# Written sequences for two interleaved halves, and unread matmuls in their norms

## The edit

Three things change. Nearly every wait of the tail's generators gets a `yield 1` ahead of it, which is a finer step; `phase` runs on to the next `yield 0`, so that what comes ahead of the weave keeps its order. In the weave of the tail `follow` replaces `weave`: for each engine a written string of the letters a (half 0) and b (half 1) says which half gives its next step (273 letters for PE, 263 for ScalarE, 325 for VectorE, 192 for GpSimd). PE's function gets `keep_warm`: matmuls of ones by ones, 504 bf16 columns each, into a bank of the half that nothing reads before it is written again. Two stand ahead of the wait for the square in the norms 2 and 5 to 10, three ahead of the wait for rstd in the norms 2 to 10.

```diff
-        def weave(first, second, lag):
-            for _ in range(lag):
-                next(first)
+        def phase(gen):
+            while next(gen, 0):
+                pass
+        def weave(first, second):
             live = [first, second]
             while live:
                 live = [g for g in live if next(g, "end") != "end"]
+        def follow(halves, first, second):
+            for half in halves:
+                next(first if half == "a" else second, 0)
+        PE_HALVES = (
+            "bbaaabbabbabaabbababaababbbababbaabbababbaaababaaababbababbbaababbabbabaabbbbababbaabababaababababba"
...
+        def keep_warm(pe, bank, n):
+            for _ in range(n):
+                pe.matmul(bank[:, 8:512].rearrange("p (a c) -> p a c", a=4), ones_b[:, :],
+                          ones_b[:, 0:126].unsqueeze(1).to_broadcast([P, 4, 126]), start=True, stop=True)
         def norm_pe(pe, f, c, src, ready):
             if c not in (3, 4):
+                yield 1
                 pe.wait_ge(*ready)
...
             yield 0
+            if c > 1 and c not in (3, 4):
+                keep_warm(pe, bk(f, 1), 2)
             pe.wait_ge(*at("n_act", f, c, "square"))
...
             yield 0
+            if c > 1:
+                keep_warm(pe, bk(f, 1), 3)
             pe.wait_ge(*at("n_pool", f, c, "rstd"))
...
         def moe_pe(pe, f, ready):
             src = XA[:, fcols(f)]
+            yield 1
             pe.wait_ge(*ready)
...
-            weave(second(), first, 0)
+            follow(PE_HALVES, first, second())
...
-            weave(tail_act(act, 1), first, 0)
+            follow(ACT_HALVES, first, tail_act(act, 1))
...
-            weave(tail_dve(dve, 1), first, 0)
+            follow(DVE_HALVES, first, tail_dve(dve, 1))
...
-            weave(tail_pool(pool, 1), first, 0)
+            follow(POOL_HALVES, first, tail_pool(pool, 1))
```

More of the change, by code:

```diff
@@ L197, in weave @@
                 live = [g for g in live if next(g, "end") != "end"]
+        def follow(halves, first, second):
[3 more added lines that the diff above has]
+            "bbaaabbabbabaabbababaababbbababbaabbababbaaababaaababbababbbaababbabbabaabbbbababbaabababaababababba"
+            "bababaababbbabbbaabbaaabaabbabaababbabababbabaababbabaabababababbababbaabababababbabaabaabbbbaaabbab"
+            "baababbaaabbbbabbaaaabababaaababaabbababaabbabbabaabababaaaaabbbbababaabb"
+        )
+        ACT_HALVES = (
+            "bbbbabbbabbbababaaabbabaaaabbbbaabbaabbaabbabbababababbabbaaabababbaabbbaabaaababbbaabbabbbababbabba"
+            "aababbbaaabbabaabbaaabbaababbabbbabaabaabbabaababaaabbbaabaabbbabbaaababbbabaabbbaababaaabbbaaabbbbb"
+            "bbaaaaaaabababbaabababbabaabbbabaaabbaaaaabbaaabaabbbbabbabaabb"
+        )
+        DVE_HALVES = (
+            "babababbabaabbbabbbbabaaaaabbbabbbabaabbaaaaabaabbaabaabbbbbbbabbbbabbaaabaabbabbbaabaabbaababbababb"
+            "abaababaabaababbbabbbbbabababaaabbaaababbaabbaaabbbaabaabbbaabbabbaaabaabbbaabbaabbbabaaabbbbaabbaaa"
+            "bababbaabaabbbaaabbabbabbabbaaaabbbbaaababaaaabbbabaaabbabbbaaabbaabbaababbbbaaabaaaaaabbbbaabbbaaaa"
+            "aabbbababbabaaababbbbaabb"
+        )
+        POOL_HALVES = (
+            "abaaaaaabbbbbbababbaaaaaaabbaabaabbaabbabbbbbbabbbabbabbabbbaabbbabbbabbbbabaabaaabaabbaababbaabbbaa"
+            "baabbabababbaaaaaabbbabbaababbabbaababaababbabbbaaabbaabababbbaaabbaaaabbabaababbabbabbaabaa"
+        )
         def cent_bank(f, c):
@@ L1536, in closing_pe @@
             pe.wait_ge(s["centre_ready"], 1)
-            next(first)
+            phase(first)
             for i in range(2, 7):
@@ L1619, in _ @@
             norms = [norm_pe(pe, f, 0, xT, x_in) for f in range(2)]
-            next(norms[0])
-            next(norms[1])
+            phase(norms[0])
+            phase(norms[1])
             pe_item(pe, "T", 0, 0, PS[:, 4, :])
             pe_item(pe, "T", 1, 0, PS[:, 5, :])
-            next(norms[0])
+            phase(norms[0])
             pe_item(pe, "K", 0, 0, PS[:, 6, :])
-            next(norms[1])
+            phase(norms[1])
             pe_item(pe, "T", 2, 0, PS[:, 7, :])
-            next(norms[0])
+            phase(norms[0])
             pe_item(pe, "K", 1, 0, PS[:, 4, :])
-            next(norms[1])
+            phase(norms[1])
             pe_item(pe, "T", 3, 0, PS[:, 5, :])
@@ L1759, in _ @@
             pool.wait_ge(s["early_in"], 16)
-            weave(norm_pool(pool, 0, 0), norm_pool(pool, 1, 0), 0)
+            weave(norm_pool(pool, 0, 0), norm_pool(pool, 1, 0))
             pool_keys(pool, 0, 0, 0)
```

## The program it belongs to

```python
x = x + L0_xattn(layernorm(x), ctx)   # 16 heads of 8, softmax over 1601 context rows
x = x + L0_attn(layernorm(x))         # 16 heads, softmax over 64 tokens
x = x + L0_ffn(layernorm(x))          # rms norm, latent attention with rotation, rms norm, 2-of-8 experts
x = x + L1_xattn(ctx, layernorm(x))   # linear attention (softmax(K) V, then softmax(Q) A), squeeze MLPs, norms
x = x + L1_attn(layernorm(x))         # self attention with a sparse causal mask
x = x + L1_ffn(layernorm(x))          # int8-like quantisation, ternary weights, depthwise convolution
```

## Where the time went without the edit

| what | before |
|---|---|
| runs | 967.8 us median of 3 (958.81 to 968.1) |
| profiled execution, own time | 960.8 us |
| its span from first to last instruction | 958.9 us |
| PE busy | 852.9 us, 89% |
| DVE, ACT, POOL busy | 594.8, 433.3, 296.2 us |
| granted TensorE clock, mean over the span | 0.911 |
| chain that ended last, by engine | PE 72%, DVE 14%, ACT 8%, issue 3%, POOL 2% |

### One profiled run, no edit

How to read it: one execution, slowest core, us unless ns; L and a number is a source line. 1 busy time by engine, 2 the same in 40 slices (tenths; PEclk the granted TensorE clock), 3 DMA queues, 4 the chain that set the end, 5 groups by cost and what they waited for, 6 DMA issues and landing times.

```text
span 958.9 us, 24149 instructions
## 1 busy us (share of the span) xinstructions
PE 852.9 (89%) x10741; PEld 593.8 (62%) x10743; DVE 594.8 (62%) x1117; ACT 433.3 (45%) x599; POOL 296.2 (31%) x317
## 2 busy tenths in 40 slices
PE   8999999999999999999999786878998778978753
PEld 5577667767766776677677464746545567645642
DVE  4866766776677677667766635464586454354576
ACT  3556666565666566565656343204110122213343
POOL 4324523542453255235324234243001000042100
PEclk9999999999999999999999797778899687689865
DMA  8011011001101110110110000000000000000000
GB/s 323 1 37 36 3 36 36 31 7 37 36 1 36 37 36 3 36 36 2 36 36 2 2 1 1 3 1 3 1 0 1 1 1 1 1 1 2 2 1 22
DMA packets 4375, 21.26 MB, mean 22 GB/s; under 512 B 672, under 2 KB 1712, under 8 KB 4144
## 3 DMA queue, kind: packets, MB, share of 16 engines
q1 hardware_dynamic: 4272, 19.72, 5.7%
HBM read 19.19 MB, written 0.52 MB: 21 GB/s over the span
## 4 chain that ended last, share of the span: by engine, by line
PE 72%; DVE 14%; ACT 8%; issue 3%; POOL 2%; another core or an unknown queue 0%; DVEq 0%; ACTq 0%; POOLq 0%
PE PS L358 9%; PE PS L404 9%; PE PS L391 8%; PE PS L413 5%; PE PS L368 5%; PE PS L352 5%; PE PS L225 3%; ACT arena L443 3%; PE PS L386 2%; PE PS L681 2%; PE PS L1022 2%; PE PS L335 2%; PE PS L873 2%; DVE mx L481 2%; PE PS L422 1%
## 5 line engine op out<-in xcount | busy, mean ns | idle before, releaser
L481 DVE TENSOR_REDUCE mx<-PS 128x1 f32<-128x400 f32 (+1 forms) x480 | 252.0, 567 | 107.5 <-PE PS L368 103.6
L443 ACT ACTIVATE arena<-PS 128x2048 f32<-128x2048 f32 (+1 forms) x112 | 196.4, 1754 | 111.3 <-PE PS L391 111.3
L391 PE MATMUL PS<-Qz,kT 32*128 32x256 f32 (+1 forms) x1664 | 121.1, 376 | 0.0
L404 PE MATMUL PS<-arena 128*32 128x192 f32 (+3 forms) x3328 | 114.4, 277 | 0.1
L358 PE MATMUL PS<-early,arena 128*128 128x256 f32 (+1 forms) x416 | 112.6, 396 | 0.0
L404 PEld LDWEIGHTS PS<-arena 128*32 128x32 f32 (+1 forms) x3328 | 82.8, 110 | 41.7 <-issue 25.4
L391 PEld LDWEIGHTS PS<-Qz,kT 32*128 32x128 f32 (+1 forms) x1664 | 95.8, 182 | 1.4
L274 POOL TENSOR_TENSOR rstd<-rstd,vecs 128x4 f32<-128x4 f32 x22 | 22.7, 1038 | 238.3 <-DVE rstd L259 238.3
L368 PE MATMUL PS<-kTb,Qzb 32*128 32x400 bf16 (+1 forms) x480 | 89.8, 334 | 0.9 <-ACT arena L452 0.5
L358 PEld LDWEIGHTS PS<-early,arena 128*128 128x128 f32 (+1 forms) x416 | 69.5, 185 | 16.7 <-DVE mx L481 5.4
L532 POOL TENSOR_TENSOR arena<-arena 128x832 f32<-128x832 f32 (+2 forms) x48 | 56.8, 1183 | 20.6 <-ACT arena L463 18.1
(11 more groups left out here) (294 smaller groups left out, 1303.7 us busy)
## 6 DMA issues: line engine op xcount, KB each, us to landing
arena<-ctx_in SPq DMA_DIRECT2D x16, 768.0 KB
late<-late_in SPq DMA_DIRECT2D x1, 4941.0 KB, 18.3
early<-early_in SPq DMA_DIRECT2D x1, 960.0 KB, 5.2
arena<-ctx_in SPq DMA_DIRECT2D x16, 32.5 KB
out<-arena SPq DMA_DIRECT2D x2, 256.0 KB, 2.0
vecs<-vecs_in SPq DMA_DIRECT2D x1, 35.5 KB, 4.9
```

The lines of the kernel that those rows point to most:

```text
L391: mm = pe.matmul(PS[0:r, g, (t % 2) * 256:(t % 2) * 256 + 256], kT[mpar][h, t * P:t * P + r], Qz[mpar][h, :, :], start=False, stop=True, s ...
L404: mm = pe.matmul(PV[32 * g:32 * g + 32, c0:c1], VK[mpar][0:r, t, 40 * g + w0:40 * g + w0 + 32], p[0:r, g, (t % 2) * 256 + c0:(t % 2) * 256 ...
L443: act.activation(PR[(mpar + i) % 2][0:r, :, 0:256 * len(ts)], PS[0:r, 0:4, 0:256 * len(ts)], ACT.Exp).then_inc(s["exp_done"], 1)
L481: dve.tensor_reduce(mx[:, g, pair, chunk:chunk + 1], J[:, 0:c.stop - c.start], AX_X, ALU.max)\
```

## A guess before measuring

After about 625 us it took PE as the busiest engine, though not saturated. New work of 14 us, less 11 by the clock and 20 by the sequences, gave about -17 from 967.8: 951 us, range 925 to 980.

## Measured

Run time went down by 3.0%.

The kernel takes 937.97 us median (934.43 to 951.73, 4 runs) against 967.5 us before (958.81 to 968.1, 4 runs). The ratio is 0.9703, with a 95% interval of 0.963 to 0.9776: about 29 us are gone. The run of 951.73 us was a slow one (granted clock 0.927, the others 0.942 and 0.943) and does not enter the ratio.

What follows compares the result with a forecast made beforehand.

Steps and rivals of the forecast that it cites:

- the gain of 17 us: Whole kernel: 14 us of new PE work less 11 by the clock less 20 by the finer sequences, from 967.8 us.
- 82 new matmuls of which part is free: Tail norms: 82 dead matmuls at 421 ns take 34.5 us of PE; 11.3 us fall into idle waits.
- The step from 23 us of new work to 14: PE's queue in the tail: up to 23 us of dead matmuls are new work, about 14 if the clock is high.
- the sequences' term: PE's three longest waits, on DVE and rstd, sum to 29.4 us; finer sequences save two thirds, 20 us.
- The clock's term: 740 to 900 us: dead columns lift the clock a tenth, so PE's 100 us of the chain shrink by 11 us.
- The last 60 us gain little: End of the kernel: PE is busy less than half the time, so a higher clock gains little there.
- The rival: Tail norms: waits already filled by the other half, clock hardly moves, sequences gain 5 us, 982 us; slower had chance 0.21.

## Afterwards

### Why the time fell, and what the prediction had right and wrong

The main cause is the written sequences, which say for each engine which half gives its next step. With them alone, all unread matmuls left out, the kernel took 939.3 us, 0.9737 of the time before (0.9673 to 0.9801); with the whole change it took 937.97 us, 0.9703 (0.963 to 0.9776). With the unread matmuls alone it took 966.39 us, 1.0034 (0.9995 to 1.0074).

What the sequences do was found by replacing parts of them. Letting both halves meet at the expert block, with whole phases in turn and no fine order, moved nothing (ratio 1.0). The written order up to the experts and whole phases behind gave 0.9868, and the written order to the end 0.9737. So, once the halves meet, half of the gain lies in the fine order of the attention blocks, which with the sequences alone brings the halves to the experts at 676.8 and 681.6 us (673.5 and 694.8 before), and half in the fine order behind. In the traces of the kernel before and of the sequences alone the tail fell from 378.4 to 352.0 us. Of the 26.4 us, 16.7 are the same matmuls done in less time, at a granted clock of 0.84 in place of 0.79, and 9.7 are less idle time of PE. At the end, the quantised feed-forward took 50.6 us for 61.0, with DVE busy 43.1 and 45.1 us: half 1 no longer comes to it 14.8 us behind half 0.

Point by point:

- Forecast: 951 us, 925 to 980, with 0.55 for faster by over 1%. Measured: 937.97 us. Direction and range held, and the sequences were rightly given the larger part; the gain of 17 us was put too low by 12.
- The unread matmuls as 82 new matmuls of which part is free: right in kind. They take 0.21 us each in a row at a high clock, 17 us in all, not the 34.5 us that 421 ns each would make, since the duration of one is not the distance to the next. The step from 23 us of new work to 14 was not worked out. The net cost was forecast as 3 us (14 of work less 11 of clock); with the sequences in place, the traces with and without them differ by 0.2 us in the tail, and the two ratios cannot be told apart.
- The step that failed is the sequences' term: two thirds of PE's three longest waits, 20 us, with no clock in it. With the sequences alone the tail fell by 26.4 us, and only 9.7 us of that are PE's idle time; 16.7 are the clock. The three waits fell from 29.4 to 22.9 us: the last block's for DVE from 11.2 to 5.7, that for rstd from 10.6 to 9.0, while the linear attention's for DVE stayed (7.6 and 8.2). Another wait for DVE in the last block grew from 7.0 to 16.4 us.
- The clock's term, a tenth from 740 to 900 us and 11 us by the unread columns, came out where they were added alone: the clock of the stretch from the linear attention to the last block went from 0.78 to 0.87. With 50 unread matmuls more, PE was busy there for 127.2 us in place of 127.6, so by an estimate at 0.21 us each some 11 us came back. But the 50 take 10.5 us themselves, and the stretch was only 2.9 us shorter. And the sum adds this term to that of the sequences, where the two overlap: the sequences alone lift the same stretch from 0.78 to 0.87, and with both it stood at 0.90 and took 137.9 us, not 137.2. With twice the unread matmuls the tail stayed at a clock of 0.86 and was 14.6 us longer.
- "The last 60 us gain little" missed: that block gave 10.5 us, because both halves come to it together and DVE, busy for 43.1 of 50.5 us, has nearly always one of them to work on. The forecast looked at PE there, which was not what bounded it. Counted from the later half's arrival the block itself is no faster (49.2 us, 46.2 before); the lag of 14.8 us is what went.
- The rival (982 us: the waits are already filled, the clock hardly moves, the sequences gain 5 us) fell with the sequences' 26.4 us, and the unread matmuls alone did move the clock. Its terms do not give its time either: 967.8 with 23 us of new work less 5 is 986 us, and with 14 it is 977.

The Trainium skill, in "TensorE: Matmul & The Clock Gate", section "HAM oscillation", advises, for a thin matmul loop that waits for DMA, to order it so that TensorE's work stands together between waits and the array stays at its full clock. Here the waits are for other engines, and this case's traces agree that order moves the clock: the same matmuls in another order had 0.84 for 0.79 over the tail. The Trainium skill, in "Perfetto Trace Analysis", section "Optimization Strategy", says that interleaving stretches with different limits may help. The last block went the other way here: before, half 1 was still in its attention while half 0 was in the block; with the sequences alone both halves ran the same block, the heaviest on DVE, side by side, and it took 50.6 us for 61.0.

Not tried: unread matmuls in the attention blocks' waits alone, which would show whether the clock there can be had without the fine order, and the fine order with half 1 kept behind.

### What to carry to other kernels

Where two independent streams share in-order engines, the order in each queue is a thing to tune by itself: the grain of the steps and the place where the streams meet have to go together, since the meeting with coarse steps was worth nothing here (ratio 1.0, and 0.9737 with fine steps). Sum PE's busy time and idle time separately for the same instructions: here busy time that shrank with a constant count of matmuls (295.3 to 278.6 us) went with the granted clock (0.79 to 0.84), and it came from the order of the work. A higher clock is not yet a gain: test unread matmuls by themselves before you keep them, and look at the stretch where they stand. Here, with the old order, they raised the clock of one stretch by 0.09, their work bought back about what they cost, and twice as many lost 14.6 us in the tail. Where two streams come to a block one behind the other, cut the trace by the later one too; part of what looks like a faster block is the lag that went.

### What the runs showed of the hardware that was not expected

The same 1,337 matmuls in two orders kept PE busy for 74.9 us at a granted clock of 0.81 and for 88.2 us at 0.69, with almost the same idle time (22.1 and 19.2 us); part of that may be the execution's. The two levels are 1.2 and 2.4 GHz: the kernel before ran at 1.00 in its first 24 us and at 0.50 in its last 19. Three unread matmuls in a row took 0.63 us in one place and 1.24 us, about twice as long, in another (from 629.52 us on, in the kernel with the unread matmuls alone).

Unread matmuls alone raised the clock of a stretch from 0.78 to 0.87 and left its length nearly as it was (156.6 and 153.7 us).

The same order of matmuls can have different clocks in two executions (0.79 and 0.70 over the same 35 us, in two programs). The spread of the kernel before goes with it: of 25 runs the fastest took 954.11 us at a mean granted clock of 0.922, and one of 968.24 us had 0.904.

The opening can lose time as well: in two traces, with the unread matmuls alone and with twice as many, the first 24 us ran at 0.86 in place of 1.00, and the tail began 7 us later (587.7 us against 580.5). What decides it is open.
